# Mamba scan loop in a 25-layer megakernel: B row and decay factors share two alternating pairs of PSUM banks, and the D product stands behind the next step's scan

## The diff under test

Banks 0, 1 and banks 4, 5 become two pairs. Decay k lies in one pair (`DA[k % 2]`), and the B row of step k+3 goes into the pair that the scan of step k has just read; ScalarE copies it out and then writes decay k+2 there. TensorE spreads B rows three steps ahead instead of two, and its order in a step becomes C row, identity matmul, B row. ScalarE's order becomes copy of B row k+3, decay k+2. VectorE does the D product of a group behind the first scan of the next group; the last group's stands where it stood.

```diff
--- before.py
+++ after.py
@@ -2359,11 +2359,11 @@
         def soft_half(b, d):
             return SOFT[b][:, 1024 * d:1024 * d + 1024]
 
-        DA = PS[:, 2048:3072]
+        DA = [PS[:, 2048:3072], PS[:, 0:1024]]
         DB = [TP[:, 2048:3072], TP[:, 3072:4096], AR[:, 23552:24576], AR[:, 24576:25600]]
         HS = [big(4)[:, 0:1024], big(4)[:, 1024:2048]]
         BS = [big(1)[:, 0:1024], big(1)[:, 1024:2048]]
-        PB_, PC_ = PS[:, 0:1024], PS[:, 1024:2048]
+        PB_, PC_ = [DA[1], DA[0]], PS[:, 1024:2048]
         MY = PS[:, 3072:4096]
         STEPS = [(b, d, j) for b in range(2) for d in range(2) for j in range(16)]
 
@@ -2402,7 +2402,7 @@
             w.wait_ge(*F.ssm_abs.on((s, 3, 1)))
             w.wait_ge(*F.ssm_bc_low.on((s, 3)))
             w.wait_ge(*F.ssm_bc_mid.on((s, 3)))
-            for k in range(-2, len(STEPS) + 1):
+            for k in range(-3, len(STEPS) + 1):
                 if 0 <= k < len(STEPS):
                     b, d, j = STEPS[k]
                     w.wait_ge(*free[2])
@@ -2411,14 +2411,6 @@
                         t = mm(e, PC_[:, cs(o)], (H["J32"][:, 16 + j:17 + j].to_broadcast([96, 128]), BC[0:96, 1024 * b + 512 * o:1024 * b + 512 * o + 512]))
                     t.then_inc(*F.ssm_c.up((s, k)))
                     free[2] = free[3] = F.ssm_hc.on((s, k))
-                if k + 2 < len(STEPS):
-                    b, d, j = STEPS[k + 2]
-                    w.wait_ge(*free[0])
-                    w.wait_ge(*free[1])
-                    for o in range(2):
-                        t = mm(e, PB_[:, cs(o)], (H["J32"][:, j:j + 1].to_broadcast([96, 128]), BC[0:96, 1024 * b + 512 * o:1024 * b + 512 * o + 512]))
-                    t.then_inc(*F.ssm_b.up((s, k + 2)))
-                    free[0] = free[1] = F.ssm_b_copied.on((s, k + 2))
                 if k >= 1:
                     b, d, j = STEPS[k - 1]
                     w.wait_ge(*F.ssm_hc.on((s, k - 1)))
@@ -2430,6 +2422,19 @@
                     t.then_inc(*F.ssm_y.up((s, k - 1)))
                     if j == 15:
                         free[6] = free[7] = F.ssm_y_added.on((s, b, d))
+                if k + 3 < len(STEPS):
+                    b, d, j = STEPS[k + 3]
+                    if k >= 0:
+                        w.wait_ge(*F.ssm_scan.on((s, k)))
+                    elif k == -1:
+                        w.wait_ge(*F.ssm_b_copied.on((s, 0)))
+                    else:
+                        for p in ((0, 1), (4, 5))[k + 3]:
+                            w.wait_ge(*free[p])
+                    for o in range(2):
+                        t = mm(e, PB_[(k + 3) % 2][:, cs(o)], (H["J32"][:, j:j + 1].to_broadcast([96, 128]), BC[0:96, 1024 * b + 512 * o:1024 * b + 512 * o + 512]))
+                    t.then_inc(*F.ssm_b.up((s, k + 3)))
+            free[0] = free[1] = F.ssm_scan.on((s, len(STEPS) - 1))
             free[4] = free[5] = F.ssm_scan.on((s, len(STEPS) - 1))
             for c in ALL:
                 w.wait_ge(*F.ssm_gated.on((s, c)))
@@ -2489,20 +2494,21 @@
                     w.wait_ge(*F.ssm_small.on((s, b, d)))
                     e.activation(soft_half(b, d), soft_half(b, d), ACT.Ln, bias=1.0).then_inc(*F.ssm_log.up((s, b, d)))
             w.wait_ge(*F.ssm_a_negated.on(s))
-            for k in range(-2, len(STEPS)):
-                if k >= 0:
-                    b, d, j = STEPS[k]
+            for k in range(-3, len(STEPS) - 2):
+                if k + 3 < len(STEPS):
+                    if k >= -1:
+                        w.wait_ge(*F.ssm_bu.on((s, k + 1)))
+                    w.wait_ge(*F.ssm_b.on((s, k + 3)))
+                    copy(e, BS[(k + 3) % 2], PB_[(k + 3) % 2]).then_inc(*F.ssm_b_copied.up((s, k + 3)))
+                if k >= -2:
+                    b, d, j = STEPS[k + 2]
                     if j == 0:
                         w.wait_ge(*F.ssm_softplus.on((s, b, d)))
-                    if k >= 1:
-                        w.wait_ge(*F.ssm_scan.on((s, k - 1)))
-                    e.activation(DA, MD[:, d, 1024 * b:1024 * b + 1024], ACT.Exp,
-                                 scale=MA[:, 16 * d + j:16 * d + j + 1]).then_inc(*F.ssm_da.up((s, k)))
-                if k + 2 < len(STEPS):
                     if k >= 0:
-                        w.wait_ge(*F.ssm_bu.on((s, k)))
-                    w.wait_ge(*F.ssm_b.on((s, k + 2)))
-                    copy(e, BS[k % 2], PB_).then_inc(*F.ssm_b_copied.up((s, k + 2)))
+                        w.wait_ge(*F.ssm_scan.on((s, k)))
+                    w.wait_ge(*F.ssm_b_copied.on((s, min(k + 3, len(STEPS) - 1))))
+                    e.activation(DA[k % 2], MD[:, d, 1024 * b:1024 * b + 1024], ACT.Exp,
+                                 scale=MA[:, 16 * d + j:16 * d + j + 1]).then_inc(*F.ssm_da.up((s, k + 2)))
             for c in ALL:
                 w.wait_ge(*F.ssm_out.on((s, c)))
                 copy(e, y[:, cs(c)], bank(c)).then_inc(*F.ssm_out_copied.up((s, c)))
@@ -2546,20 +2552,26 @@
                     w.wait_ge(*F.ssm_log.on((s, b, d)))
                     w.wait_ge(*F.ssm_relu.on((s, 2 * b + 1, d)))
                     e.tensor_tensor(m, m, soft_half(b, d), ALU.add).then_inc(*F.ssm_softplus.up((s, b, d)))
+            def y_added(k):
+                b, d, j = STEPS[k]
+                t_ = slice(1024 * b, 1024 * b + 1024)
+                w.wait_ge(*F.ssm_y.on((s, k)))
+                w.wait_ge(*F.ssm_du.on((s, b, d)))
+                stt(e, MU[:, d, t_], MU[:, d, t_], W("D")[:, d:d + 1], MY, ALU.mult, ALU.add).then_inc(*F.ssm_y_added.up((s, b, d)))
+
             for k, (b, d, j) in enumerate(STEPS):
-                t_, db, hs = slice(1024 * b, 1024 * b + 1024), DB[k % 4], HS[k % 2]
+                db, hs = DB[k % 4], HS[k % 2]
                 if k == 0:
                     w.wait_ge(*F.ssm_softplus.on((s, 1, 1)))
                 w.wait_ge(*F.ssm_da.on((s, k)))
                 w.wait_ge(*F.ssm_bu.on((s, k)))
-                e.tensor_tensor_scan(hs, DA, db, 0.0, ALU.mult, ALU.add).then_inc(*F.ssm_scan.up((s, k)))
+                e.tensor_tensor_scan(hs, DA[k % 2], db, 0.0, ALU.mult, ALU.add).then_inc(*F.ssm_scan.up((s, k)))
+                if j == 0 and k:
+                    y_added(k - 1)
                 w.wait_ge(*F.ssm_scan.on((s, k)))
                 w.wait_ge(*F.ssm_c.on((s, k)))
                 e.tensor_tensor(db, hs, PC_, ALU.mult).then_inc(*F.ssm_hc.up((s, k)))
-                if j == 15:
-                    w.wait_ge(*F.ssm_y.on((s, k)))
-                    w.wait_ge(*F.ssm_du.on((s, b, d)))
-                    stt(e, MU[:, d, t_], MU[:, d, t_], W("D")[:, d:d + 1], MY, ALU.mult, ALU.add).then_inc(*F.ssm_y_added.up((s, b, d)))
+            y_added(len(STEPS) - 1)
             for c in ALL:
                 w.wait_ge(*F.ssm_y_added.on((s, c // 2, 0)))
                 e.tensor_tensor(MZ[:, 0, cs(c)], MZ[:, 0, cs(c)], MU[:, 0, cs(c)], ALU.mult).then_inc(*F.ssm_gated.up((s, c)))
```

## The computation

```python
delta = jax.nn.softplus(dt @ dt_w + dt_b)
A = -jnp.exp(A_log)
dA = jnp.exp(jnp.einsum('bld,dn->bldn', delta, A))
dBu = jnp.einsum('bld,bln,bld->bldn', delta, Bm, u)

def step(hst, inp):
    dA_t, dBu_t, C_t = inp
    hst = dA_t * hst + dBu_t
    y = jnp.einsum('bdn,bn->bd', hst, C_t)
    return (hst, y)
...
y = ys.transpose(1, 0, 2) + u * D
y = y * jax.nn.silu(z)
return y @ out_proj_w
```

## Baseline

| what | value |
|---|---|
| median of 3 runs | 4389.55 us (4382.19 to 4393.57) |
| profiled execution, its own time | 4389.5 us |
| its span in the trace | 4387.7 us |
| PE busy | 3848.2 us (88%) |
| DVE busy | 2977.0 us (68%) |
| ACT busy | 2361.9 us (54%) |
| POOL busy | 1222.8 us (28%) |
| chain that ended last: PE PS L512 | 31% of the span |
| chain that ended last: DVE AR L2555 (the scan) | 3% |
| chain that ended last: ACT PS L2499 (the decay) | 1% |

### One profiled run, no edit

The page is one execution under the profiler, slowest core; times in us unless marked ns, Lnnn a source line. Parts: engine busy times, 40 slices in busy tenths (PEclk is TensorE's granted clock), DMA queues, the critical chain, the costliest instruction groups (busy, mean ns, idle before and its releaser), DMA issues.

```text
span 4387.7 us, 62994 instructions
## 1 busy us (share of the span) xinstructions
PE 3848.2 (88%) x22576; PEld 1859.8 (42%) x22576; DVE 2977.0 (68%) x7850; ACT 2361.9 (54%) x4061; POOL 1222.8 (28%) x1835
## 2 busy tenths in 40 slices
PE   8899969999889989998886778998988999969999
PEld 5222335555422235555542234555554334433343
DVE  4899565777589967777437984666666873278732
ACT  3477743666457765665446543444453773327732
POOL 1100022433310013333023652111113333433334
PEclk8799978999879998999988998999997999979999
DMA  1100002222020012221000000000011100011000
GB/s 56 25 20 16 15 35 77 58 58 60 22 60 16 16 54 58 58 60 38 12 5 0 0 9 9 9 9 17 9 40 27 27 13 1 31 26 25 16 0 10
DMA packets 57936, 120.46 MB, mean 27 GB/s; under 512 B 17140, under 2 KB 17140, under 8 KB 56344
## 3 DMA queue, kind: packets, MB, share of 16 engines
q1 hardware_dynamic: 56472, 114.87, 9.8%
q10 hardware_dynamic: 1152, 1.57, 0.2%
HBM read 40.88 MB, written 1.05 MB: 10 GB/s over the span
## 4 chain that ended last, share of the span: by engine, by line
PE 54%; DVE 27%; ACT 7%; POOL 4%; issue 4%; SPq 2%; DMA 1%; ACTq 0%; POOLq 0%; DVEq 0%
PE PS L512 31%; DVE SM L1275 7%; PE PS L1185 7%; PE PS L1137 5%; DVE AR L2555 3%; PE PS L2751 3%; DVE AR L516 2%; PE PS L1167 2%; PE PS L539 1%; ACT PS L2499 1%; POOL SV L609 1%; DVE AR L597 1%; SPq L2090 1%; DVE AR L1986 1%; PE PS L1897 1%
## 5 line engine op out<-in xcount | busy, mean ns | idle before, releaser
L512 PE MATMUL PS<-AR,WS 128*128 128x512 f32 (+1 forms) x2112 | 1046.2, 634 | 76.9 <-DVE AR L516 30.6
L1237 ACT ACTIVATE AR<-PS 128x1024 f32<-128x1024 f32 (+3 forms) x896 | 788.9, 931 | 204.1 <-PE PS L1167 198.8
L1275 DVE TENSOR_REDUCE SM<-PS 128x1 f32<-128x512 f32 x1280 | 803.5, 683 | 72.2 <-PE PS L1137 70.8
L519 ACT ACTIVATE AR<-PS 128x512 f32<-128x512 f32 (+6 forms) x568 | 358.3, 635 | 517.1 <-PE PS L512 397.8
L512 PEld LDWEIGHTS PS<-AR,WS 128*128 128x128 f32 (+1 forms) x2112 | 398.2, 200 | 529.1 <-issue 399.9
L1137 PE MATMUL PS<-AR 51*128 51x512 bf16 (+3 forms) x1792 | 506.3, 381 | 64.9 <-DVE SM L1275 16.9
L1185 PE MATMUL PS<-AR 128*32 128x512 f32 (+3 forms) x3584 | 446.5, 571 | 2.5 <-POOL AR L1327 1.9
L1928 ACT ACTIVATE AR<-AR,SM 128x128 f32<-128x128 f32 x512 | 248.0, 486 | 269.5 <-DVE SM L516 266.9
L1137 PEld LDWEIGHTS PS<-AR 51*128 51x128 bf16 x1792 | 133.1, 94 | 599.0 <-DVE SM L1275 405.4
L512 PE MATMUL PS<-AR,H 115*115 115x128 bf16 (+3 forms) x912 | 210.8, 310 | 103.5 <-DVE TP L2558 37.5
L1167 PE MATMUL PS<-AR 51*128 51x512 bf16 (+3 forms) x1792 | 288.0, 365 | 8.3 <-ACT AR L1237 5.3
(11 more groups left out here) (319 smaller groups left out, 6844.3 us busy)
## 6 DMA issues: line engine op xcount, KB each, us to landing
TP<-RAW SPq DMA_DIRECT2D x512, 64.0 KB, 2.0
AR<-AR SPq DMA_DIRECT2D x720, 32.0 KB
VXT<-AR SPq DMA_DIRECT2D x120, 128.0 KB, 2.4
WS<-wall SPq DMA_DIRECT2D x4, 3654.5 KB, 11.1
WS<-wall SPq DMA_DIRECT2D x8, 902.5 KB, 4.5
WS<-wall SPq DMA_DIRECT2D x2, 3334.5 KB, 10.5
WS<-wall SPq DMA_DIRECT2D x1, 2384.0 KB, 8.8
WS<-wall SPq DMA_DIRECT2D x1, 1543.5 KB, 5.9
```

The lines of the kernel that those rows point to most:

```text
L512: t = e.matmul(o, l, r, start=(n == 0), stop=(n == len(pairs) - 1))
L519: return e.activation(o, i, ACT.Copy, scale=1.0)
L1237: e.activation(pv[:, :, off:512], sv[:, :, off:512], ACT.Exp, scale=scale).then_inc(*F.at_exp.up((s, u, p2)))
L1275: e.tensor_reduce(top, bank(ring(n + g), m), AX.X, ALU.max).then_inc(*F.at_max.up((s, k, i, rr, k0, g)))
```

## A guess before measuring

VectorE was taken to set the scan loop's pace. Each inner group end would cost about 1.35 us instead of 5.7, three giving 13 us (0.3% of the kernel), hence 4376.7 us, range 4368 to 4388.

## Timing with the edit

The kernel needs nearly the same time, 0.22% less.

| | before | after |
|---|---|---|
| median of 12 runs | 4386.47 us (4382.19 to 4393.57) | 4381.32 us (4367.41 to 4387.47) |
| ratio after / before | | 0.9978, 95% interval 0.9968 to 0.9987 |
| span of the profiled execution | 4387.7 us | 4375.2 us |
| start of the first scan to start of the last | 237.62 us | 222.61 us |
| VectorE idle, waiting for a decay in the scan loop | 5.6 us, 8 times | 0.6 us, once |

By the ratio the kernel is 0.22% faster, 9.7 us (5.7 to 14.0). The two medians lie only 5.15 us apart (0.12%), just outside that interval, so the gain of the whole kernel is known to a few microseconds only. The scan loop alone is 15.0 us shorter. The last two rows come from the trace: the loop lasted from 2366.57 to 2604.19 us before, and from 2364.76 to 2587.37 us after.

A forecast was written before the change was run, and what follows sets the result against it.

The forecast's parts named there:

- the main term: Inner group ends of the scan loop: each costs about 1.35 us instead of 5.7; three of them give 13 us.
- the clock at the group ends: TensorE at inner group ends: its gap shrinks to about 2 us, and the granted clock is expected to hold.
- the steady steps: Scan loop, 3.48 us per step: second decay buffer removes nothing, since ScalarE already makes each decay while VectorE multiplies.
- the loop's start: Start of the scan loop, at low clock: stays as it is within half a microsecond.
- late scans: Behind inner group ends: granted clock 0.76 after TensorE's idle time, identity matmul 3.41 us instead of 1.88, so decays come late.
- The longer chain: Scan loop: 3.2 of 4.7 us, hidden; rival: B rows delayed 0.4 us on 64 steps, about 4402 us; slower 0.08.

## Review

### Why the prediction was right, and where its steps missed

The prediction was 4376.7 us, 0.3% faster than before, with a range of 4368 to 4388; measured were 4381.32 us and 0.22%. The direction, the place and the main term held. Three side steps missed: the clock at the group ends, the steady steps, and the loop's start. Part of the gain was given back behind the loop, which the prediction did not have. The loop gained 15.0 us and the whole stage 13.4, so that the stage comes so near the forecast 13 is partly luck: the missed terms are worth 1.9 us more, the loss behind the loop 1.7 us less.

**The main cause: VectorE's wait at the three inner group ends.** The prediction said that VectorE sets the pace of the scan loop and loses 5.7 us at each inner group end, from 2.85 us of waiting for the identity matmul, the D product's own 1.2 us and late scans behind it, and that 1.35 us would stay. Measured were 5.71 us before and 1.39 after; the wait fell to 0.22 us (predicted about 0.15). Three times 4.32 us are 13.0 of the 15.0 us by which the loop got shorter. Of these 13.0, the wait itself is 7.9 us (2.63 each) and late scans are nearly all of the rest (about 1.6 each). With the D product moved alone, and nothing else changed, the loop lost 9.8 us; with the new banks and order alone 7.35. The two overlap by 2.2 us, since both remove late scans behind a group end.

**Where the late scans came from.** The prediction blamed TensorE's granted clock, which is confirmed: with 20 matmuls filling the 4.8 us in which TensorE was idle, the clock stayed at 1.00 (2.4 GHz), an identity matmul stayed at 1.88 us instead of 3.62, and the loop took 232.8 us instead of 237.6. That is 1.6 us per group end. (The prediction had 3.41 us for the slow identity matmul: that is the share of it in the chain that ended last, while 1.88 is a duration of the timeline. In the timeline the pair is 3.62 and 1.88; no term of the sum hung on it.) TensorE's idle time before, and the work behind it at the low clock, in the timeline of the kernel before at the second group end:

```profile
2492.72 1.89 PE L512 MATMUL PS<-AR,H 96*128 96x512 bf16 x4 [4.83 <-DVE TP L2558]
...
2494.41 3.62 PE L2429 MATMUL PS<-TP,CS 128*128 128x512 f32 x4
```

The chain that ended last shows at the same place how the low clock got into VectorE's path (start, duration, what):

```profile
2492.72 1.89 PE PS L512 x4
...
2498.03 0.94 PE PS L512 x4
...
2499.06 1.02 ACT AR L519
2500.08 1.02 ACT PS L2499
```

It runs over C and B rows at the low clock, the identity matmul, the next rows, then the copy of the B row and only behind it, in ScalarE's order, the decay that the scan at 2501.12 waited for. The Trainium skill, page "TensorE: Matmul & The Clock Gate", section "What's actually happening", says that the throttled state is the default and activity releases it; the traces agree, with 0.76 behind the idle time and 1.00 with the gap filled.

**The step that failed: "the clock will hold".** It did not. TensorE's gap at a group end shrank to 2.03 us, as forecast, but the granted clock fell behind the second and third group ends all the same (0.88 over 14 us at both in one trace, 0.83 over 10 us at both in the other). This cost next to nothing. The decay of step k+2 can now be made while scan k+1 runs, and has 1.6 us of slack in a steady step, so the delay on TensorE hardly reaches VectorE: behind the second group end four scans took 13.87 us against 13.82 at the steady pace. With one decay buffer and the D product moved, the same fall to 0.88 made scans 0.67 us late at each group end.

**The second step that failed: "the second decay buffer removes nothing in the steady steps".** The prediction's reason was that ScalarE makes the decay while VectorE multiplies. It does, but in the kernel before the decay ended just late enough to set the start of the next scan. A steady step there was the scan (2.290 us), 0.034 us until the decay began, the decay (1.118) and 0.033 us until the next scan: 3.475 us. First the kernel before, then the changed one:

```profile
2480.38 1.22 DVE L2558 TENSOR_TENSOR AR<-AR,PS 128x1024 f32<-128x1024 f32 x1
2480.39 1.12 ACT L2499 ACTIVATE PS<-AR,SM 128x1024 f32<-128x1024 f32 x1
...
2481.53 2.29 DVE L2555 TENSOR_TENSOR_SCAN AR<-PS,AR 128x1024 f32<-128x1024 f32 x1
```

```profile
2390.45 1.12 ACT L2510 ACTIVATE PS<-AR,SM 128x1024 f32<-128x1024 f32 x1
...
2392.06 1.22 DVE L2573 TENSOR_TENSOR AR<-AR,PS 128x1024 f32<-128x1024 f32 x1
...
2393.20 2.28 DVE L2568 TENSOR_TENSOR_SCAN AR<-PS,TP 128x1024 f32<-128x1024 f32 x1
```

After the change the decay ends 1.63 us ahead of the scan that reads it, and a step is the scan and the product alone: 3.455 us, 1.3 us less over the loop. The step was 3.475 us in all three kernels with one decay buffer and 3.454 to 3.456 in those with two. Of the 0.020 us, 0.012 lie between the start of the product and the next scan; the rest lies in the scan, which takes 2.281 us instead of 2.290, and why was not isolated.

**The third: "the loop's start stays within half a microsecond".** The first four steps, at low clock, lost 0.8 us over the steady pace instead of 1.4, a gain of 0.6: before, two of these scans waited for their decay (0.63 and 0.64 us), after, one (0.60). It comes with the banks alone too, and not with the D product. The Trainium skill, page "PSUM — Partial Sum Buffer", section "Specifications (TRN2)", says that ScalarE and VectorE access PSUM side by side at full bandwidth as long as they do not meet in a bank; this trace agrees, as a decay still takes 1.12 us beside a scan, and the scan is no slower for it.

**The longer chain did not bite.** The rival way to a slower kernel was the chain from a scan's end over B row, copy and decay to the scan two steps later, estimated at 3.2 us of 4.7. In the steady steps of the changed kernel a scan ends at 2388.57, the next B row starts at 2388.63, its copy at 2389.33, and the decay behind it ends at 2391.57: 3.0 us, 1.6 us ahead of the scan that reads it (2393.20). It stays hidden.

**What was given back, and what stays open.** Behind the loop four chunks go through the output projection. From the last scan's start to the first addition to X 17.2 us passed before and 18.9 in both traces of the change. Over 4 us at the start of the projection the granted clock was 1.00 before and 0.60 after (length, busy PE, PEld, DVE, ACT, POOL, granted clock, DMA share, GB/s):

```profile
2612.19:2616.19 4.00, 4.00 (x11) 1.71 (x10) 3.46 (x3) 1.20 (x2) 2.30 (x2) 1.00 0.00 0
```

```profile
2595.37:2599.37 4.00, 4.00 (x7) 1.61 (x6) 3.44 (x3) 0.60 (x1) 2.29 (x2) 0.60 0.00 0
```

The first row is from the kernel before, the second from the changed one; TensorE's last gaps ahead of this place are nearly the same (1.15 and 1.97 us before, 1.13 and 1.98 after), and a matmul took up to 1061 ns instead of 592 to 697. The kernel before with the filled gaps shows the same 18.9 us (its gaps here are 1.15 and 1.98 us), the two kernels with half of the change 17.2. So in three of six traces the clock fell here, with the same work just ahead; what decides it was not found. The stage as a whole, from its first instruction on GpSimd to the first addition to X, is 13.4 us shorter (327.9 to 314.4 us). The whole kernel is 9.7 us faster by the ratio, with an interval of 5.7 to 14.0 that holds the 13.4, but only 5.15 us by the medians, so the whole times do not confirm the 13 us as a size. Whether the unchanged layers behind the stage give some of it back can't be told: from that addition to the end of the span single traces took 1766.3 us before, 1768.9 and 1770.0 with the change and 1767.4 to 1775.4 in the three other variants, whose code there is the same.

### What to carry to other kernels

When the engine that sets the pace of a loop must consume the result of a slower chain, put the consumer one iteration back, behind the next independent piece of its own work: here a wait of 2.85 us became 0.63 by moving one instruction past one scan of 2.28 us, and 0.22 with the slower chain's last matmul put ahead of work that could wait. Count the gap's shadow as well as the gap: here TensorE's idle time was followed by a lower clock, and the steps behind paid 1.6 us per gap, until a second buffer gave the chain slack. A step that two chains of nearly the same length fill (scan and decay 3.475 us, scan and product 3.455) is set by the longer, even where the busiest engine shows no idle time. A gain of 15 us in a loop can be read from a trace to a tenth of a microsecond, yet showed as 5 us between the medians and as 10 us, 4 us either way, in the ratio of a kernel of 4380 us.

### What the runs showed of the hardware

- A gap of 2.03 us on TensorE, in a loop where it otherwise works about 80% of the time (27.7 of 34 us), was followed by a fall of the granted clock at two of three group ends and by none at the first, in both traces. Gaps of 2.51 us (D product moved alone), 3.58 us (banks alone) and 4.83 us (before) were followed by a fall at all three group ends.
- Filling the 4.83 us gaps with matmuls whose result nobody reads paid for itself within the loop: 4.8 us less for 60 matmuls. Behind the loop 1.7 us of it were lost again, and a gain of the whole kernel was not shown.
- The output projection, the same work at the same distances, ran at another clock in three of six traces (0.60 against 1.00 over 4 us, 1.7 us longer). The Trainium skill, page "TensorE: Matmul & The Clock Gate", section "What's actually happening", calls the warm-up run-variable. That is said of the rise of the clock from run to run of one kernel; the fall here came at the same place in both traces of the changed kernel, and differed between kernels.
